# The last block's attention: channel-wise head sums, earlier normalisation, an out-projection begun beside the last head

## The chip, the cores and the metric

The kernel runs on one core of one Trainium2 chip. The metric is the device time of one execution in microseconds (us). A core has five engines with a queue of instructions each, which run their own queue strictly in order and wait for each other by semaphores: PE (TensorE: matrix products and transposes, results in the eight banks of PSUM), DVE (VectorE), ACT (ScalarE), POOL (GpSimd) and SP (here: issues the DMAs).

## The reference

Four stages follow one another on x of shape (4, 512, 512), each added to x: a top-k mask, a small attention, a GRU over 512 steps, and a diffusion-transformer block. Only the last block is touched. It runs with 16 heads of 128 channels (`INNER` = 2048), 512 tokens and 512 channels of x:

```
x1 = ln(x) * (1 + scale1) + shift1
q, k, v = split(x1 @ qkv_w + qkv_b)                  # 16 heads of 128
attn = softmax(q @ k.T * 128 ** -0.5)                # per head, 512 x 512
x = x + gate1 * ((attn @ v) as 2048 columns @ out_w + out_b)
x2 = ln(x) * (1 + scale2) + shift2
x = x + gate2 * (gelu(x2 @ ffn_w1 + ffn_b1) @ ffn_w2 + ffn_b2)
```

## The kernel before

**Layout and precision.** Tokens are cut into four tiles t of 128 rows (`TT` = 4). Every fp32 operand of a product is held as a high and a low fp16 half, and `products` issues three matmuls (high*high, high*low, low*high) for one product. `dit_phase` loops over the four batches on every engine (three in a hardware loop, the last one written out). One batch goes through: values V for all heads, then 16 heads of attention, then the out-projection with the second layer norm, then the two MLP products.

**One head.** `Heads.run` writes the order. A head has four steps, one for each tile t of queries. In a step PE issues, in order: the scores of tile t (three matmuls 128x512 into the bank S[t % 2], L1807), half of a q or k projection for the next head (six matmuls 128x512, `project`), the four fp32 transposes of the probabilities of the tile before (`pe_turn`, L679), and the values product of the tile three steps back (`pe_values`: the turned probabilities stand in the array, V passes, 12 matmuls of 128 columns). A matmul appears in the rows with the lines 583 to 585 of `products`.

**DVE in a step** issues: at t = 1 and 3 a `take` (low half of the next head's q or k, L2190), then the row maximum of the scores (`dve_max`, L709), the scaled bias from it (L715), the reciprocal of the row sum of the tile two steps back (L720), the low half of that tile's turned probabilities (L723), and for the tile three steps back the output, PSUM times the reciprocal into `O` (`dve_out`, L729, 128x128). **ACT** issues the high halves (`take` L2081, `act_copy` L703) and the exponential with its row sum (`act_exp`, L697, followed by an instruction that reads the accumulator). The softmax's division stands in `dve_out`, after the values product.

**After the heads.** `O` holds rows of tokens; the out-projection contracts over channels, so `turn_heads` transposes it, 16 blocks for each tile (L1978), ACT and DVE split the result into halves (`high_heads` L2100, `low_heads` L2209), and `project_out(t, heads)` adds up 48 matmuls for tile t. `add_attention` (L2216 to L2231) gates, adds and normalises a tile on DVE, `turn_tile` (L1996) transposes it, `modulated_tile` makes the MLP's input, and `hidden` begins the MLP on three of the four tiles.

**Weights.** SP loads q and k weights of head h into slot h % 2 (`load_qk`, 512 KB) when that slot's head has been projected. The MLP's first weights `w_1` (4096 KB) overwrite those of V when V is summed.

Of the kernel before, what the change touches and what calls it, by code (L numbers as in the profile page):

```python
# [61 lines left out]
def at(i, n=1):  # L62
    return bass.ds(i, n)
# [563 lines left out]
class Heads:  # L627
# [104 lines left out]
    def run(self, eng, heads, first_unit, current, turn, done, beside=None, turn_lag=1, done_lag=None, tail=1,  # L732
# [31 lines left out]
        for more in range(self.lag):  # L764
            for stage, lag in stages:
                if more < lag:
                    stage(heads - 1, TT + more - lag, end + more - lag)

# [980 lines left out]
def dit_phase(nc, const, a, store, mod, region, given, first_loaded, gates_dram, x_in, out):  # L1749
# [5 lines left out]
    with ExitStack() as ctx:  # L1755
# [3 lines left out]
        big = m.sb("big", [P, TT, INNER])  # L1759
        O = big  # L1760
        A = big[:, :, 0:D]
        xn = big[:, :, D:2 * D]
        y32 = big[:, :, 2 * D:3 * D]
        V = m.sb("V", [P, 2, TT, INNER], F16)
        hid = V[:].rearrange("p e t n -> p e (t n)").rearrange("p e (f t) -> p e f t", f=FT)
        qk = m.sb("qk", [P, 2, 2, 2, T], F16)
        oT = [[V[:, e, slot, :].rearrange("p (h q) -> p h q", h=H) for e in range(2)] for slot in range(2)]
# [20 lines left out]
        tile_bank = [bank[6], bank[7], bank[0], bank[1]]  # L1788
# [6 lines left out]
         qk_sum, qk_hi, qk_lo, o_turned, oh_ready, ol_ready, att_sum, att_gated, a_ready, x_again, hid_sum, hid_ready,  # L1795
# [5 lines left out]
             "o_turned oh_ready ol_ready att_sum att_gated a_ready x_again hid_sum hid_ready hh_ready hl_ready "  # L1801
# [3 lines left out]
        def scores(pe, s, h, t):  # L1805
            for (qe, ke) in ((0, 0), (0, 1), (1, 0)):
                mm = pe.matmul(s, qk[:, hs.parity, 0, qe, t * P:(t + 1) * P], qk[:, hs.parity, 1, ke, :],  # L1807
                               start=(qe + ke == 0), stop=(qe == 1))
            return mm

        hs = Heads(
            m, S=[bank[0][:], bank[1][:]], PT=[bank[2][:], bank[3][:]], O=[bank[4][:, 0:DH], bank[5][:, 0:DH]],
            ident=const["ident"][:], scores=scores,
            values=lambda h, s: (V[:, 0, s, at(h * DH, DH)], V[:, 1, s, at(h * DH, DH)]),
            out=lambda h, t: O[:, t, at(h * DH, DH)],
            scale=UNSCALE * UNSCALE * float(DH) ** -0.5, lag=3)
# [10 lines left out]
        def _(sp):  # L1827
# [10 lines left out]
            def batch(b, more):  # L1838
# [8 lines left out]
                load_qk(1, 1)  # L1847
                sp.wait_ge(v_sum, (b + 1) * (TT * C))
# [6 lines left out]
                with sp.Fori(0, (H - 2) // 2) as pair:  # L1855
# [48 lines left out]
        def _(pe):  # L1904
# [23 lines left out]
            def batch(b, more):  # L1928
# [29 lines left out]
                def current(h, t, u):  # L1958
                    if t == 0:
                        pe.wait_ge(qk_lo, b * (2 * H) + h * 2 + 2)  # L1960
                    hs.pe_scores(pe, h, t, u)

                def beside(h, t, left):
                    if t < 3 and left >= 1:
                        project(h + 1, (t + 1) // 2, 1 - hs.parity, hs.nth[0], (t + 1) % 2)
                    if t == 3 and left >= 2:
                        pe.wait_ge(qk_lo, b * (2 * H) + h * 2 + 3)
                        project(h + 2, 0, hs.parity, hs.nth[1], 0)

                hs.run(pe, H, b * (H * TT), current, lambda h, t, u: hs.pe_turn(pe, t, u),  # L1970
                       lambda h, t, u: hs.pe_values(pe, h, t, u), beside, tail=3)

                def turn_heads(t):
                    for q in range(4):
                        if t >= 1:
                            pe.wait_ge(ol_ready, b * (4 * TT) + 4 * (t - 1) + q + 1)
                        for h in range(4):
                            mm = pe.transpose(bank[q][:, h * P:(h + 1) * P],  # L1978
                                              O[:, t, (4 * q + h) * P:(4 * q + h + 1) * P], const["ident"][:])
                        mm.then_inc(o_turned, 1)  # L1980

                def project_out(t, heads):
                    if heads[0] == 0:
                        pe.wait_ge(ol_ready, b * (4 * TT) + 4 * t + 4)
                        pe.wait_ge(att_gated, b * TT + t + 1)
                    for h in heads:
                        mm = products(pe, work[t % 2][:], (oT[t % 2][0][:, h, :], oT[t % 2][1][:, h, :]),
                                      (w_out[:, 0, h, :], w_out[:, 1, h, :]), h == 0, h == H - 1)
                    if heads[-1] == H - 1:
                        mm.then_inc(att_sum, 1)  # L1990

# [9 lines left out]
                pe.wait_ge(hs.out_copied, (b + 1) * (H * TT) + hs.CREDIT)  # L2001
                pe.wait_ge(wo_loaded, (b + 1) * 16)
                turn_heads(0)
                turn_heads(1)
                project_out(0, range(H))
                for t in range(1, TT):
                    if t + 1 < TT:
                        turn_heads(t + 1)
                    project_out(t, low_heads)
                    turn_tile(t - 1)  # L2010
                    project_out(t, high_heads)
# [46 lines left out]
        def _(act):  # L2058
# [12 lines left out]
            def batch(b, more):  # L2071
# [15 lines left out]
                def before(h, t, left):  # L2087
                    if t in (1, 3) and left:
                        take(h + 1, t // 2, 1 - hs.parity)

                hs.run(act, H, b * (H * TT), lambda h, t, u: hs.act_exp(act, t, u),
                       lambda h, t, u: hs.act_copy(act, t, u), lambda h, t, u: None, before=before, tail=3)
                act.preload_act_table(ACT.Sqrt)

                def high_heads(t):
                    for q in range(4):
                        act.wait_ge(o_turned, b * (4 * TT) + 4 * t + q + 1)
                        if t >= 2:
                            act.wait_ge(att_sum, b * TT + t - 1)
                        act.activation(oT[t % 2][0][:, 4 * q:4 * q + 4, :].rearrange("p h q -> p (h q)"),  # L2100
                                       bank[q][:], ACT.Copy, scale=XS * UNSCALE).then_inc(oh_ready, 1)
# [8 lines left out]

                high_heads(0)
                high_heads(1)
                for t in range(TT):
                    tile_root(t)
                    if t + 2 < TT:
                        high_heads(t + 2)
                    if t == TT - 1:
                        act.preload_act_table(ACT.Gelu)
                    tile_high(t)
# [10 lines left out]
                if more:  # L2130
                    parts_of_rows(b + 1)

# [5 lines left out]
        def _(dve):  # L2138
# [41 lines left out]
            def batch(b, more):  # L2180
# [16 lines left out]
                def before(h, t, left):  # L2197
                    if t in (1, 3) and left:
                        take(h + 1, t // 2, 1 - hs.parity)

                hs.run(dve, H, b * (H * TT), lambda h, t, u: hs.dve_max(dve, t, u),
                       lambda h, t, u: hs.dve_copy(dve, t, u), lambda h, t, u: hs.dve_out(dve, h, t, u),
                       turn_lag=2, before=before, tail=3)

                def low_heads(t):
                    for q in range(4):
                        dve.wait_ge(oh_ready, b * (4 * TT) + 4 * t + q + 1)
# [160 lines left out]
```

## Time and profile before

| | us |
|---|---|
| median of 3 runs | 4035.68 (4032.46 to 4038.71) |
| the profiled execution | 4039.63 |
| its span, first to last instruction | 4037.8 |
| PE busy | 3698.8 (92%) |
| DVE busy | 2725.4 (67%) |
| ACT busy | 2164.3 (54%) |

The block that is changed fills the last 1520 us of the span, four batches of about 379 us. A row's duration runs from the start to the last write of an instruction; the next one of the same engine can start earlier. So the distance of two starts tells what an instruction costs its engine, and the duration what its reader waits for.

### The profile page before, as it was taken

The page shows a single profiled execution, that of the slowest core. Times are in us where ns is not written, and L with a number is a line of the kernel's source. Part 1 is how long each engine was busy: PE and PEld are TensorE (multiplying, and loading weights), DVE is VectorE, ACT ScalarE, POOL GpSimd, SP SyncE. Part 2 cuts the span into 40 slices and gives each one's busy share as a digit, 9 for nine tenths or more (in the row PEclk, how much of TensorE's full clock was granted, in tenths as well). Part 3 has the DMA queues.
Part 4 walks back from the last instruction along what each step waited for, and adds up shares of the span by engine and source line. Part 5 has one row for each costly group of instructions (what it writes and reads, how often), then busy time and mean ns, then how long its engine had stood idle before and what let it go on. Part 6 is the DMA issues. An engine that isn't in the chain of part 4 may idle for free. (4 is left out here: it accounts for less than half of the span.)

```text
span 4037.8 us, 176331 instructions
## 1 busy us (share of the span) xinstructions
PE 3698.8 (92%) x69596; PEld 2779.1 (69%) x69596; DVE 2725.4 (67%) x10590; ACT 2164.3 (54%) x7481; POOL 480.0 (12%) x415
## 2 busy tenths in 40 slices
PE   3368888879999999999999998999999999999999
PEld 2235555554699999999999996565456546654664
DVE  8868788786677777777777776475367536753763
ACT  7538678667755555555555553453245325532542
POOL 1107356354000000000000000000100100010001
PEclk9989999999755555555555556999999999999999
DMA  2113133231000000000000003211221131023102
GB/s 84 50 51 112 51 92 99 59 121 32 4 6 6 6 6 6 6 6 6 6 6 6 6 6 138 78 47 43 111 89 37 42 153 57 27 84 125 42 16 94
DMA packets 114477, 203.42 MB, mean 50 GB/s; under 512 B 44140, under 2 KB 76908, under 8 KB 111992
## 3 DMA queue, kind: packets, MB, share of 16 engines
q1 hardware_dynamic: 114296, 201.00, 14.9%
q8 instruction: 114, 1.87, 0.2%
q14 instruction: 67, 0.55, 0.0%
HBM read 160.05 MB, written 32.52 MB: 48 GB/s over the span
## 5 line engine op out<-in xcount | busy, mean ns | idle before, releaser
L1565 PE MATMUL gru_sum_n<-gru_state_parts,w_hh_hi 128*128 128x8 f16 x8192 | 499.6, 174 | 0.0
L1555 PE MATMUL gru_sum_n<-gru_state_parts,w_hh_lo 128*128 128x4 f16 x8192 | 488.9, 168 | 0.0
L1555 PEld LDWEIGHTS gru_sum_n<-gru_state_parts,w_hh_lo 128*128 128x128 f16 x8192 | 376.5, 104 | 0.0
L1565 PEld LDWEIGHTS gru_sum_n<-gru_state_parts,w_hh_hi 128*128 128x128 f16 x8192 | 376.5, 104 | 0.0
L697 ACT ACTIVATE dit_prob<-dit_bank,dit_head_nbias 128x512 f32<-128x512 f32 x256 | 175.9, 687 | 351.9 <-DVE dit_head_nbias L715 351.5
L1698 DVE TENSOR_TENSOR_SCAN gru_n_in<-gru_reset_gate,gru_sum_n 128x32 f32<-128x32 f32 x1024 | 225.6, 220 | 54.8
L1555 PE MATMUL gru_sum_rb<-gru_state_parts,w_hh_lo 128*128 128x4 f16 x4096 | 261.2, 168 | 0.0
L1645 ACT ACTIVATE gru_reset_gate<-gru_r_in 128x8 f32<-128x8 f32 x512 | 111.1, 217 | 268.4 <-DVE gru_r_in L1694 268.4
L1565 PE MATMUL gru_sum_ra<-gru_state_parts,w_hh_hi 128*128 128x8 f16 x4096 | 254.1, 169 | 0.0
L1565 PE MATMUL gru_sum_za<-gru_state_parts,w_hh_hi 128*128 128x8 f16 x4096 | 254.1, 169 | 0.0
L1565 PE MATMUL gru_sum_zb<-gru_state_parts,w_hh_hi 128*128 128x8 f16 x4096 | 254.1, 169 | 0.0
L1555 PE MATMUL gru_sum_ra<-gru_state_parts,w_hh_lo 128*128 128x4 f16 x4096 | 252.1, 166 | 0.0
L1555 PE MATMUL gru_sum_zb<-gru_state_parts,w_hh_lo 128*128 128x4 f16 x4096 | 252.1, 166 | 0.0
L1555 PE MATMUL gru_sum_za<-gru_state_parts,w_hh_lo 128*128 128x4 f16 x4096 | 252.1, 166 | 0.0
L1694 DVE TENSOR_REDUCE gru_r_in<-gru_sum_ra 128x8 f32<-128x16 f32 x512 | 89.3, 174 | 236.4 <-PE gru_sum_ra L1565 236.4
L1661 ACT ACTIVATE gru_hist<-gru_state 128x16 f32 x512 | 118.6, 232 | 237.9 <-DVE gru_state L1698 237.9
L1698 DVE TENSOR_TENSOR_SCAN gru_state_parts<-gru_keep_gate,gru_new_and_old 128x24 f16<-128x24 f32 x1024 | 212.4, 207 | 45.7
L1889 POOL TENSOR_TENSOR dit_gated_bias<-dit_gates,dit_bias_rows 128x1024 f32<-128x1024 f32 x4 | 9.4, 2346 | 1821.8 <-DVE dit_bias_rows L2177 1555.6
L679 PE MATMUL small_bank<-ident,small_prob 128*128 128x128 f32 x1024 | 167.9, 288 | 55.3 <-DVE small_turned L806 39.2
L1807 PE MATMUL dit_bank<-dit_qk 128*128 128x512 f16 x768 | 207.6, 379 | 1.3 <-DVE dit_qk L2190 1.3
L800 ACT ACTIVATE small_prob<-small_bank,small_head_nmax 128x512 f32<-128x512 f32 x256 | 176.2, 690 | 55.5 <-DVE small_head_nmax L709 51.6
L583 PE MATMUL dit_bank<-dit_yh,dit_w_qk 128*128 128x512 f16 x512 | 194.4, 380 | 6.6 <-DMA dit_w_qk<-w_qk_parts 6.6
(343 smaller groups left out, 12404.2 us busy)
## 6 DMA issues: line engine op xcount, KB each, us to landing
dit_w_qk<-w_qk_parts SPq DMA_DIRECT2D x64, 512.0 KB, 3.6
room<-w_parts SPq DMA_DIRECT2D x8, 4096.0 KB, 12.3
room<-w_v_parts SPq DMA_DIRECT2D x5, 4096.0 KB, 12.2
room<-w_out_parts SPq DMA_DIRECT2D x4, 4096.0 KB, 15.4
small_given_w<-in_L_cond_qkv_w SPq DMA_DIRECT2D x48, 256.0 KB, 3.1
w_qk_parts<-small_parts_w SPq DMA_DIRECT2D x32, 256.0 KB, 2.1
small_given_w<-in_L_cond_ffn_w SPq DMA_DIRECT2D x32, 256.0 KB, 3.7
w_parts<-small_parts_w SPq DMA_DIRECT2D x32, 256.0 KB, 2.4
```

Source lines behind the costliest of these rows:

```text
L583: pe.matmul(out, lh, rh, start=start, stop=False)
L679: mm = pe.transpose(self.PT[t % 2][:, s * P:(s + 1) * P], self.prob[:, t % 2, s * P:(s + 1) * P], self.ident)
L697: act.activation(self.prob[:, t % 2, :], self.S[t % 2], ACT.Exp, bias=bias[:, t:t + 1], scale=self.scale, accum_out=self.rsum[:, t:t + 1]) ...
L800: act.activation(self.prob[:, t % 2, :], self.S[t % 2], ACT.Exp, bias=self.nmax[:, t:t + 1])\
L1555: mm = pe.matmul(columns[:, j, 0], w_hh[1][:, k, c:c + P], parts[:, par, 0, k, :, LAST], start=opens, stop=False, skip_group_check=True)
L1565: mm = pe.matmul(columns[:, j], w_hh[0][:, k, c:c + P], parts[:, par, :, k, :, LAST], start=opens, stop=False, skip_group_check=True)
L1645: act.activation(reset[:, A, :, GATED], r_in[:, A], ACT.Sigmoid, scale=1.0 / GS).then_inc(r_a, 1)
L1661: act.activation(hist[:, :, :, at(i)].rearrange("p f b o -> p f (b o)"), state[:, 1 - par, :, :, LAST], ACT.Copy).then_inc(kept, 1)
L1694: return dve.tensor_reduce(out, columns.rearrange("p (f e b) -> p f b e", e=2, b=B), AX.X, ALU.add)
L1698: return dve.tensor_tensor_scan(line(out), line(factor), line(term), 0.0, ALU.mult, ALU.add)
L1807: mm = pe.matmul(s, qk[:, hs.parity, 0, qe, t * P:(t + 1) * P], qk[:, hs.parity, 1, ke, :], start=(qe + ke == 0), stop=(qe == 1))
L1889: pool.tensor_tensor(gb[:], gates[:], rows[:], ALU.mult).then_inc(gated, 1)
```

## The change

**Heads.** A new class `TurnedHeads` replaces `Heads` in this block. The division moves: `dve_norm` waits for the exponential of the same tile, takes the reciprocal, and multiplies the whole 128x512 tile of probabilities in place, before PE transposes it. V now stands in the array and the turned probabilities of all four tiles pass, so one matmul makes 512 columns (all tokens of the head) with channels on the partitions: `pe_values` issues three matmuls for each of four blocks s, up to five steps later. `dve_out` and the new `act_out` write the two fp16 halves of a head once for each head into `oT` ("heads_T"), in the form in which the out-projection needs it.

**After the heads.** `turn_heads`, `high_heads` and `low_heads` are gone. `project_out` has four banks of its own (`att_bank`); 12 heads of its tile 0 and the first of tile 1 are put beside the last head (and 9 matmuls beside the last step of head 14), in the place of projections that this head doesn't have.

**Memory and loads.** The 32 KB tile `big` is gone; A, xn and y32 lie in V, the MLP's `hid` in `oT`, and ACT waits at the batch's end for the last reader of A. The loads of heads 2 and 3 are issued before that of `w_1`.

```diff
+class TurnedHeads:
+    LEVEL = 4096.0
...
+    def pe_turn(self, pe, h, t, parity):
+        u = self.unit(h, t)
+        pe.wait_ge(self.normed, u + 3)
...
+    def pe_values(self, pe, h, s, parity):
...
+        mm = products(pe, self.O[parity], self.values(h, s),
+                      (self.turned[:, parity, 0, s, :], self.turned[:, parity, 1, s, :]), s == 0, s == TT - 1)
...
+    def act_out(self, act, h, s, parity):
+        if s == TT - 1:
+            act.wait_ge(self.head_summed, self.nth_head(h) + 3)
+            act.activation(self.out(h, 0), self.O[parity], ACT.Copy, scale=self.out_scale).then_inc(self.out_hi, 1)
...
+    def dve_norm(self, dve, h, t, parity):
+        u = self.unit(h, t)
+        dve.wait_ge(self.exp_done, u + 1)
+        dve.reciprocal(self.rinv[:, t:t + 1], self.rsum[:, t:t + 1]).then_inc(self.rinv_ready, 1)
+        dve.wait_ge(self.rinv_ready, u + 1)
+        dve.tensor_scalar(self.prob[:, t % 2, :], self.prob[:, t % 2, :], self.rinv[:, t:t + 1], self.LEVEL, ALU.mult,
+                          ALU.mult).then_inc(self.normed, 1)
...
+    def dve_out(self, dve, h, s, parity):
+        if s == TT - 1:
+            dve.wait_ge(self.out_hi, self.nth_head(h) + 1)
+            dve.scalar_tensor_tensor(out=self.out(h, 1), in0=self.O[parity], scalar=self.out_scale, in1=self.out(h, 0),
+                                     op0=ALU.mult, op1=ALU.subtract).then_inc(self.out_lo, 1)
...
 # SP
                 load_qk(1, 1)
+                for parity in range(2):
+                    sp.wait_ge(qk_sum, b * (2 * H) + (parity * 2 + 2))
+                    load_qk(2 + parity, parity)
                 sp.wait_ge(v_sum, (b + 1) * (TT * C))
                 sp.dma_start(w_1, store.w1).then_inc(w1_loaded, 16)
...
 # PE
+                    elif t == 3 and hs.left == 1:
+                        pe.wait_ge(wo_loaded, (b + 1) * 16)
+                        pe.wait_ge(qk_lo, b * (2 * H) + 2 * H - 1)
+                        project_out(0, range(0, 3))
+                    else:
+                        project_out((t + 1) // 4, range(3 * ((t + 1) % 4), 3 * ((t + 1) % 4) + 3))
+                def first_rows_out():
+                    project_out(0, range(H - 4, H - 2))
+                    project_out(1, range(3, 6))
+                hs.run(pe, H, b, ((scores_of, 0), (beside, 0), (hs.pe_turn, 1), (hs.pe_values, 5)), first_rows_out)
...
-                turn_heads(0)
-                turn_heads(1)
-                project_out(0, range(H))
...
+                project_out(0, range(H - 2, H - 1))
+                project_out(1, range(6, H - 1))
+                project_out(0, range(H - 1, H))
+                project_out(1, range(H - 1, H))
+                project_out(2, low_heads)
+                turn_tile(0)
...
 # ACT
+                hs.run(act, H, b, ((take_next, 0), (hs.act_out, 6), (hs.act_exp, 0), (hs.act_copy, 1)))
 # DVE
+                hs.run(dve, H, b, ((hs.dve_copy, 2), (next_keys, 0), (hs.dve_max, 0), (next_queries, 0), (hs.dve_norm, 0),
+                                   (hs.dve_out, 6)))
```

DVE, two steps in the middle of a head (t = 2 and t = 3 of the two-head loop), before; `dit_exp_done` is ACT's exponential, here that of two steps back, and the semaphore of the `take` is printed by the name of an earlier holder:

```order
L709 TENSOR_REDUCE dit_head_nmax<-dit_bank 128x1 [waits dit_scores_ready]
L715 TENSOR_SCALAR dit_head_nbias<-dit_head_nmax 128x1 [waits dit_max_raw]
L720 RECIPROCAL dit_head_rinv<-dit_head_rsum 128x1 [waits dit_exp_done]
L723 TENSOR_TENSOR dit_turned<-dit_bank,dit_turned 128x512 [waits dit_copied_by_act]
L727 REGISTER_ALU
L729 ISA [waits dit_rinv_ready,dit_pv_ready]
L729 TENSOR_SCALAR dit_big<-dit_bank,dit_head_rinv 128x128
L2189 REGISTER_ALU
L2190 ISA [waits edge_ties_counted]
L2190 SCALAR_TENSOR_TENSOR dit_qk<-dit_bank,dit_qk_b,dit_qk 128x512
```

The same place after the change, where `dit_exp_done` is that of the tile whose maximum stands two rows above:

```order
L866 TENSOR_REDUCE dit_head_nmax<-dit_bank 128x1 [waits dit_scores_ready]
L868 TENSOR_SCALAR dit_head_nbias<-dit_head_nmax 128x1 [waits dit_max_raw]
L874 RECIPROCAL dit_head_rinv<-dit_head_rsum 128x1 [waits dit_exp_done]
L876 TENSOR_SCALAR dit_prob<-dit_prob,dit_head_rinv 128x512 [waits dit_rinv_ready]
L881 REGISTER_ALU
L882 TENSOR_TENSOR dit_turned<-dit_bank,dit_turned 128x4x128 [waits dit_turned_hi]
L2336 REGISTER_ALU
L2337 ISA [waits edge_ties_counted]
L2337 SCALAR_TENSOR_TENSOR dit_qk<-dit_bank,dit_qk_b,dit_qk 128x512
```

What moved: the four small outputs of a head are gone, a 128x512 multiplication has come, and it and the reciprocal stand behind a wait for the exponential of the same step.

PE, one step of the last head after the change (names: `dit_heads_T` is `oT`, `room` the out-projection's weights):

```order
L1960 MATMUL dit_bank<-dit_qk 128x512 x3
L2115 REGISTER_ALU
L583 MATMUL dit_bank<-room,dit_heads_T 128x512
L584 MATMUL dit_bank<-room,dit_heads_T 128x512
L585 MATMUL dit_bank<-room,dit_heads_T 128x512
...
L826 MATMUL dit_bank<-ident,dit_prob 128x128 x4
L583 MATMUL dit_bank<-dit_turned,dit_V 128x512
L584 MATMUL dit_bank<-dit_turned,dit_V 128x512
L585 MATMUL dit_bank<-dit_turned,dit_V 128x512
```

What moved: nine matmuls of the out-projection (three of them shown) stand between the scores and the transposes, where this head had nothing before.

## Rows read from the trace of the kernel before

**Rows 1.** Windows: stretch; busy (count) of PE, PEld, DVE, ACT, POOL; PEclk; DMA share; GB/s.
```profile
2640.40:2664.80 24.40, 24.40 (x204) 16.16 (x202) 17.47 (x45) 12.88 (x30) 0.00 (x0) 1.00 0.14 43
...
2567.50:2761.50 194.00, 189.93 (x1570) 125.96 (x1570) 137.74 (x350) 102.97 (x223) 0.00 (x0) 1.00 0.16 53
2946.80:3140.90 194.10, 189.88 (x1571) 125.87 (x1571) 137.77 (x350) 102.97 (x223) 0.00 (x0) 1.00 0.16 53
3326.10:3522.20 196.10, 191.56 (x1570) 127.09 (x1570) 137.75 (x350) 102.98 (x223) 0.00 (x0) 0.99 0.16 52
3706.50:3898.30 191.80, 189.70 (x1570) 125.98 (x1570) 137.66 (x350) 102.86 (x223) 0.00 (x0) 1.00 0.15 48
...
3336.00:3340.00 4.00, 3.96 (x21) 2.80 (x22) 0.38 (x1) 1.13 (x3) 0.00 (x0) 0.59 0.09 35
```

**Rows 2.** Timeline of PE, one step: start, us, engine, line, operation, tiles, count.
```profile
2640.43 0.81 PE L1807 MATMUL dit_bank<-dit_qk 128*128 128x512 f16 x3
...
2642.37 0.60 PE L679 MATMUL dit_bank<-ident,dit_prob 128*128 128x128 f32 x4
2642.81 0.22 PE L583 MATMUL dit_bank<-dit_V,dit_turned 128*128 x1
```

**Rows 3.** Timeline of PE from the last head's end to the MLP, first batch.
```profile
2761.55 4.52 PE L1978 MATMUL dit_bank<-ident,dit_big 128*128 128x128 f32 x32 [0.44 <-DVE dit_big L729]
...
2812.15 0.33 PE L583 MATMUL dit_bank<-dit_yh,room 128*128 128x384 f16 x1
```

**Rows 4.** Waits of PE: line, waited for, us in total, times, longest.
```profile
PE dit_bank L583 <- DMA dit_w_qk<-w_qk_parts: 6.6, 3, 2.5
```

**Rows 5.** Timelines of DVE and ACT: the loop's turn, a step, the last head.
```profile
2604.15 0.35 DVE L729 TENSOR_SCALAR dit_big<-dit_bank,dit_head_rinv 128x128 f32 x1 [0.32 <-PE dit_bank L585]
2604.69 0.69 DVE L709 TENSOR_REDUCE dit_head_nmax<-dit_bank 128x1 f32<-128x512 f32 x1 [0.19 <-PE dit_bank L1807]
...
2644.32 0.75 DVE L2190 SCALAR_TENSOR_TENSOR dit_qk<-dit_bank,dit_qk_b,dit_qk 128x512 f16<-128x512 f32 x1
2644.99 0.68 DVE L709 TENSOR_REDUCE dit_head_nmax<-dit_bank 128x1 f32<-128x512 f32 x1
2645.70 0.15 DVE L715 TENSOR_SCALAR dit_head_nbias<-dit_head_nmax 128x1 f32<-128x1 f32 x1
...
2645.89 0.69 ACT L697 ACTIVATE dit_prob<-dit_bank,dit_head_nbias 128x512 f32<-128x512 f32 x1 [1.71 <-DVE dit_head_nbias L715]
2646.48 0.19 ACT L697 ACTIVATION_READ_ACCUMULATOR dit_prob<-dit_bank,dit_head_nbias 128x1 f32 x1
...
2749.41 0.67 DVE L723 TENSOR_TENSOR dit_turned<-dit_bank,dit_turned 128x512 f16<-128x512 f32 x1
2750.00 0.34 DVE L729 TENSOR_SCALAR dit_big<-dit_bank,dit_head_rinv 128x128 f32<-128x128 f32 x1
2750.26 0.68 DVE L709 TENSOR_REDUCE dit_head_nmax<-dit_bank 128x1 f32<-128x512 f32 x1
```

**Rows 6.** Timeline of ACT and DVE in the small attention: DVE behind an accumulator.
```profile
265.27 0.19 ACT L1043 ACTIVATION_READ_ACCUMULATOR small_tmp<-X  x1
...
265.49 0.17 DVE L1136 TENSOR_SCALAR small_ss<-small_ss 128x4 f32<-128x4 f32 x1 [6.52 <-ACT small_tmp L1043]
```

**Rows 7.** Timeline of DVE in `add_attention`.
```profile
2779.50 0.16 DVE L2229 RECIPROCAL dit_rstd<-dit_rstd 128x1 f32<-128x1 f32 x1 [0.27 <-ACT dit_rstd L2105]
2779.70 0.55 DVE L2231 TENSOR_SCALAR dit_big<-dit_big,dit_mv,dit_rstd 128x512 f32<-128x512 f32 x1
2780.16 2.48 DVE L2209 SCALAR_TENSOR_TENSOR dit_V<-dit_bank,dit_V 128x512 f16<-128x512 f32 x4
```

**Rows 8.** Groups by line and shape: busy us, mean ns of one, idle before.
```profile
L2161 DVE TENSOR_SCALAR dit_big<-dit_bank,dit_mod 128x512 f32<-128x512 f32 x16 | 11.8, 802 | 2.4 <-PE dit_bank L1910 2.4
...
L2216 DVE SCALAR_TENSOR_TENSOR dit_big<-dit_bank,dit_gates 128x512 f32<-128x512 f32 x16 | 11.1, 691 | 63.4 <-PE dit_bank L585 63.4
L411 DVE SCALAR_TENSOR_TENSOR room<-room,edge_rscale,given_x 128x512 f32<-128x512 f32 x16 | 11.0, 747 | 0.1
```

More of the change, by code:

```diff
@@ L1847, in batch @@
                 load_qk(1, 1)
+                for parity in range(2):
+                    sp.wait_ge(qk_sum, b * (2 * H) + (parity * 2 + 2))
+                    load_qk(2 + parity, parity)
                 sp.wait_ge(v_sum, (b + 1) * (TT * C))
@@ L1854, in batch @@
                       .then_inc(x_loaded, 16)
[L1855 removed]
+                with sp.Fori(1, (H - 2) // 2) as pair:
                     for parity in range(2):
@@ L1956, in batch @@
                 project(1, 0, 1, 1, 0)
[L1958 to L1980, printed above, removed]
                 def project_out(t, heads):
-                    if heads[0] == 0:
-                        pe.wait_ge(ol_ready, b * (4 * TT) + 4 * t + 4)
-                        pe.wait_ge(att_gated, b * TT + t + 1)
+                    pe.wait_ge(hs.out_lo, b * H + heads[-1] + 3)
                     for h in heads:
-                        mm = products(pe, work[t % 2][:], (oT[t % 2][0][:, h, :], oT[t % 2][1][:, h, :]),
+                        left = lambda e: oT[:, e, h, t * P:(t + 1) * P]
+                        mm = products(pe, att_bank[t][:], (left(0), left(1)),
                                       (w_out[:, 0, h, :], w_out[:, 1, h, :]), h == 0, h == H - 1)
@@ L2085, in batch, with take_next @@
                 take(0, 1, 0, bank[2:4])
[L2087 to L2092, printed above, removed]
-                act.preload_act_table(ACT.Sqrt)
[L2095 to L2101, printed above, removed]
+                def take_next(act, h, t, parity):
+                    if t in (1, 3) and hs.left:
+                        take(h + 1, t // 2, 1 - parity)
+                hs.run(act, H, b, ((take_next, 0), (hs.act_out, 6), (hs.act_exp, 0), (hs.act_copy, 1)))
+                act.preload_act_table(ACT.Sqrt)
                 def tile_root(t):
@@ L2109, in tile_high @@
                     act.activation(columns(yh, t), tile_y32[t % 2], ACT.Copy).then_inc(tile_yh, 1)
[L2111 to L2119, printed above, removed]
+                tile_root(0)
+                tile_root(1)
+                tile_high(0)
+                tile_root(2)
+                tile_high(1)
+                tile_high(2)
+                tile_root(3)
+                act.preload_act_table(ACT.Gelu)
+                tile_high(3)
                 with act.Fori(0, FT // 4) as g:
@@ L2195, in batch, with next_keys, next_queries @@
                 take(0, 1, 0, bank[2:4])
[L2197 to L2207, printed above, removed]
-                        part = lambda e: oT[t % 2][e][:, 4 * q:4 * q + 4, :].rearrange("p h q -> p (h q)")
-                        dve.scalar_tensor_tensor(out=part(1), in0=bank[q][:], scalar=XS * UNSCALE, in1=part(0),
-                                                 op0=ALU.mult, op1=ALU.subtract).then_inc(ol_ready, 1)
+                def next_keys(dve, h, t, parity):
+                    if t == 3 and hs.left:
+                        take(h + 1, 1, 1 - parity)
+                def next_queries(dve, h, t, parity):
+                    if t == 1 and hs.left:
+                        take(h + 1, 0, 1 - parity)
+                hs.run(dve, H, b, ((hs.dve_copy, 2), (next_keys, 0), (hs.dve_max, 0), (next_queries, 0), (hs.dve_norm, 0),
+                                   (hs.dve_out, 6)))
                 def add_attention(t):
```

168 lines of the change are left out of this document (135 added, 33 removed).

## The prediction

> **What bounds the kernel now.** I read the windows of the block's stages first. In the middle of the heads PE is busy for all of the time, at full clock, and eight steps take 24.40 us, so 3.05 us a step and 12.20 a head; DVE is busy for 17.47 of them [rows 1]. PE's timeline of one step then gives the parts: three score and six projection matmuls 1.94 us (0.216 each), four transposes 0.44, and what is left of 3.05 for the 12 values matmuls, 0.67 [rows 2]. So PE bounds the heads, and an engine beside it has 3.05 us a step before it shows.
>
> From a batch's first scores to its first transpose of `O` the four batches take 194.0, 194.1, 196.1 and 191.8 us, mean 194.0 [rows 1]; from there to the MLP's first matmul it is 2812.15 - 2761.55 = 50.6 [rows 3]. Together 244.6 us a batch. Of this stretch PE's own work is: 546 matmuls 128x512 of scores and projections (64 x 3 and 59 x 6) 117.9, values 64 x 0.67 = 42.6, probabilities turned 64 x 0.44 = 28.2, `O` turned 64 x 0.136 = 8.7 (32 of them lead the next row by 4.36, with the wait for their copies far below it), out-projection 192 x 0.216 = 41.5, three tiles turned 1.3: 240.2. The remaining 4.4 us are waits. Half are those for q and k weights: 6.6 us in three of the batches [rows 4], and behind the longest, 2.5 us in batch three, the granted clock was 0.59 in the next 4 us [rows 1], near the lower of its two levels (1.2 of 2.4 GHz). The fourth batch has none, and 8.7 us over it in the other three sum to 2.2 a batch. The other half stands at the heads' end, waits like the 0.44 shown [rows 3].
>
> **What goes.** (a) Turning `O`, 8.7 us of PE a batch, and the copies around it. (b) Values: 12 matmuls of 512 columns a head replace 48 of 128, 12 x 0.216 = 2.59 against 2.68; 1.1 us a batch. (c) The wait for weights: heads 2 and 3 are asked for ahead of `w_1`, which has 200 us until it is read; 2.2 a batch. (d) The waits at the heads' end, 2.2: PE now has out-projection there. Head 15's own tail, from its last sums through ACT's and DVE's copies of 0.6 and 0.7 us, is covered by 30 matmuls of tiles 0 and 1, 6.5 us; `turn_tile(0)` by 24 of tile 2 (5.2 us) and three of tile 1, against 3.7 us of `add_attention`. PE's work in the stretch becomes 930 matmuls x 0.216 = 200.9, and 28.2 and 1.3 of transposes: 230.4 us.
>
> **What comes.** On DVE the division moves ahead of the transposes, and DVE must wait in its queue for the exponential of the step that it is in. Queued behind that wait are the multiplication, which PE's transposes wait for, and the next copy and maximum. So ACT's exponential, beside DVE until now, enters a serial chain, and one step of DVE is: maximum to bias 0.71, bias to exponential 0.19, exponential to its accumulator 0.59, accumulator 0.19 [rows 5], accumulator's end to DVE 0.03 [rows 6], reciprocal to the next operation 0.20 [rows 7], the multiplication N, copy to the next operation 0.59 [rows 5]. That is 2.50 + N.
>
> The trace has no such multiplication. The nearest is L2231, the same operation and shape with two per-partition operands, 0.55 us and 0.46 from start to start [rows 7]; the new one has one of them and a constant. L2161 with two against L2216 with none is 802 to 691 ns, 55 ns for each [rows 8]. So I take 0.49 and N = 0.40. The ends: 0.26, start to start of a multiplication by one per-partition operand 128 wide [rows 5], and 0.66, the 747 ns of a pass over SBUF with one such operand less the same 0.09 [rows 8]. Nothing in the rows lets it be below zero.
>
> With N = 0.40 a step is 2.90, under PE's 3.03. But a head adds the keys' `take` at t = 3 (0.67, [rows 5]) and the head's output at t = 1 (0.60, as the four of L2209 in 2.48, [rows 7]). The queries' `take` at t = 1 lies in the 1.00 us between bias and reciprocal and is hidden. A head of DVE is 4 x 2.90 + 1.27 = 12.87. PE's is 48 x 0.216 + 4 x 0.44 = 12.13. PE can run only about 1.4 us ahead of the maximum, so over a head it takes DVE's pace and stalls 0.74 us. In 15 heads that is 11.1 us. Where the two-head loop turns back, DVE's next operation came 0.54 us after the start of the last one [rows 5]; behind a multiplication of 0.40 that is up to 0.14 more, six times: 0.8. The last head has nine out-projection matmuls a step in the place of six: 3.68 us, PE's again, no stall. ACT in a step has exponential 0.68, copy 0.50, at t = 1 a `take` 0.6 and the new output 0.5: 2.3 us, hidden.
>
> **The sum.** 230.4 + 11.9 = 242.3 us a batch against 244.6: 2.3 less, 9.2 in four batches, from 4039.6 to 4030.4 for an execution like the profiled one. That one lies 3.9 above the median, and the lower clock of batch three (about 2 us) may not be in the median run; then 2 us less is won there. 4035.7 - 9.2 = 4026.5, with half or more of the 2 us taken back: **4028 us**. Below 4027.6 or above 4043.8 I call it faster or slower (0.2%, about what a measurement of this kernel tells from no change). A gain of 14.2 us a batch is all but spent on a new stall of 11.9, and each 0.01 us of N is 0.01 x 4 x 15 x 4 = 2.4 us. With N = 0.46, L2231's own, stalls are 15.5 a batch and the time 4042.
>
> **Rivals.**
> 1. A short multiplication. With N = 0.26 a step is 2.76, a head 12.31, the stall 0.18: 3.5 us a batch with the loop's turns, 10.7 less than before, 4036 - 43 = 3993. For it: the operation has a constant and works in place. Against it: the 512-wide row is 0.55. The Trainium skill's page "VectorE: DVE Perf Modes" (section on the TRN2 errata) gives a pass SBUF to SBUF as 58 cycles and one for every two fp32 elements here; by it L2231 would take an estimated 0.33 us, and this rival would be the forecast. The trace disagrees: 0.55 [rows 7].
> 2. The other side, slower: the in-place multiplication runs at one element a cycle, 0.747 us, N = 0.66. A step is 3.16, a head 13.91, stalls 27.5 a batch, 13.3 more than before: 4036 + 53 = 4089. It decides from N = 0.48 on. For it: other fp32 passes over SBUF take this long [rows 8]; against it: L2231, also from fp32 SBUF to fp32 SBUF, doesn't.
> 3. The clock falls in the new stalls. After 2.5 us of waiting it stood at 0.59 for some 4 us [rows 1, 4], which cost 2.0 us more than in the batches with waits of about 2 us. If one of two heads paid that, 30 x 2.0 = 60 us: 4088. Against it: the waits at the heads' end, 0.44 us the one shown [rows 3], lie in windows with a clock of 1.00 [rows 1]. On the side of the rival is the Trainium skill's page "TensorE: Matmul & The Clock Gate" (section on a second failure mode), which tells of a kernel whose short idles between groups of matmuls moved the clock up and down; no row here shows that.
> 4. The change of loads does nothing (the weights still collide with another transfer): 8.7 us stay, 4037, no change. Against it: the fourth batch, which loads no next x beside them, has no wait.
>
> **Chances.** Forecast 0.66 (own range 4014 to 4044, N from 0.35 to 0.47), rival 1 0.12 (half of it above 4004, N from 0.30 to 0.35), rival 2 0.10, rival 3 0.04, rival 4 0.08. Within the forecast half lies below 4027.6 and hardly a tenth above 4043.8. Faster: 0.33 + 0.12 = 0.45. Slower: 0.05 + 0.14 = 0.19. No change: 0.36. The range of 4004 to 4050 leaves out half of rival 1 and rivals 2 and 3, together 0.20.
>
> **What would show it.** In the middle of the heads PE's busy share falls from all of the time to about 94%, its waits name the new multiplication (at the transposes), and two heads take 25.7 to 26 us instead of 24.4; DVE waits for the exponential in every step; the multiplication's row reads 0.49 us. From the last transposes of probabilities to the MLP PE has no wait over 0.3 us, and the first two heads no wait for q and k weights. Wrong: two heads still at 24.3 (the chain isn't serial, some 45 us faster), or at 27 and more, or a granted clock below 1.00 in the heads.

## The result and the profile after

| | before | after |
|---|---|---|
| median, 14 runs each (us) | 4033.84 | 4026.56 |
| ratio, 95% interval | | 0.9981 [0.9973, 0.9989] |
| the profiled execution (us) | 4039.63 | 4030.28 |
| its span (us) | 4037.8 | 4028.5 |
| PE, DVE, ACT busy (us) | 3698.8, 2725.4, 2164.3 | 3681.6, 2772.9, 2152.2 |

The changed kernel is 7.3 us faster, 0.19%, just inside the 0.2% that was called no change. 4028 was forecast, 7.7 us below the 4035.7 of before; the medians of 14 runs lie 1.8 and 1.4 us below these two figures. Against the limit as it was written in microseconds, 4027.6, the median is 1 us on the other side.

The windows of the changed kernel, against [rows 1] and [rows 3]. Columns: stretch, length, busy (count) of PE, PEld, DVE, ACT, POOL, the granted clock, DMA share, GB/s. The first four go in each batch from the first scores to the last transposes of probabilities, the fifth holds two heads, the last goes from those transposes to the MLP's first matmul.

```profile
2566.00:2772.65 206.65, 201.13 (x1024) 101.22 (x1025) 156.39 (x363) 105.04 (x235) 0.00 (x0) 1.00 0.18 61
2943.53:3150.32 206.79, 201.14 (x1023) 101.10 (x1024) 156.41 (x363) 105.04 (x235) 0.00 (x0) 1.00 0.18 61
3320.99:3527.62 206.63, 201.14 (x1023) 101.22 (x1024) 156.40 (x363) 105.03 (x235) 0.00 (x0) 1.00 0.18 61
3697.75:3903.19 205.44, 200.81 (x1023) 101.49 (x1024) 156.38 (x363) 104.94 (x235) 0.00 (x0) 1.00 0.17 56
2640.00:2665.88 25.88, 25.13 (x129) 12.57 (x128) 19.83 (x47) 13.42 (x30) 0.00 (x0) 1.00 0.13 41
2772.65:2809.23 36.58, 36.54 (x177) 17.25 (x176) 17.84 (x40) 5.58 (x10) 0.00 (x0) 1.00 0.00 1
```

With 36.58, 36.59, 36.59 and 36.49 us behind the last transposes, the four batches take 243.23, 243.38, 243.22 and 241.93 us from the first scores to the MLP, mean 242.9; before they took 244.6. The clock is 1.00 in all of them. The heads got longer and what follows them got shorter. PE's list of waits has none behind the last head; in the heads PE has many short ones. The waits of PE in the whole block (us in total, times, longest) no longer hold the weights of [rows 4], and the multiplication and the keys' `take` (L2337) have come:

```profile
PE dit_bank L826 <- DVE dit_prob L876: 8.6, 32, 0.3
PE dit_bank L583 <- issue: 3.7, 17, 0.5
PE dit_bank L1960 <- DVE dit_qk L2337: 3.6, 8, 0.6
```

DVE's timeline of a step in the middle of a head, to be held against [rows 5], shows the serial chain: maximum, bias, 0.85 us of waiting for the exponential, reciprocal, multiplication, copy, next maximum.

```profile
2629.93 0.68 DVE L866 TENSOR_REDUCE dit_head_nmax<-dit_bank 128x1 f32<-128x512 f32 x1
2630.64 0.15 DVE L868 TENSOR_SCALAR dit_head_nbias<-dit_head_nmax 128x1 f32<-128x1 f32 x1
2631.64 0.16 DVE L874 RECIPROCAL dit_head_rinv<-dit_head_rsum 128x1 f32<-128x1 f32 x1 [0.85 <-ACT dit_prob L847]
2631.84 0.49 DVE L876 TENSOR_SCALAR dit_prob<-dit_prob,dit_head_rinv 128x512 f32<-128x512 f32 x1
2632.24 0.68 DVE L882 TENSOR_TENSOR dit_turned<-dit_bank,dit_turned 128x512 f16<-128x512 f32 x1
2632.84 0.68 DVE L866 TENSOR_REDUCE dit_head_nmax<-dit_bank 128x1 f32<-128x512 f32 x1
```

ACT's timeline of the same step: the exponential starts 0.19 behind the bias and its accumulator is read 0.58 later.

```profile
2630.83 0.69 ACT L847 ACTIVATE dit_prob<-dit_bank,dit_head_nbias 128x512 f32<-128x512 f32 x1 [1.65 <-DVE dit_head_nbias L868]
2631.41 0.19 ACT L847 ACTIVATION_READ_ACCUMULATOR dit_prob<-dit_bank,dit_head_nbias 128x1 f32 x1
```

From maximum to maximum it is 2.91 us, forecast 2.90, and the multiplication takes 0.49 and 0.40 from start to start, as assumed. The same two operations where the two-head loop turns back are 0.61 to 0.65 apart, here 0.62:

```profile
2641.84 0.49 DVE L876 TENSOR_SCALAR dit_prob<-dit_prob,dit_head_rinv 128x512 f32<-128x512 f32 x1
2642.46 0.69 DVE L882 TENSOR_TENSOR dit_turned<-dit_bank,dit_turned 128x512 f16<-128x512 f32 x1
```

Over the whole block the groups (busy us, mean ns of one | idle time before) say the same: 256 multiplications of 487 ns, and 167 us that DVE stands before its reciprocals.

```profile
L876 DVE TENSOR_SCALAR dit_prob<-dit_prob,dit_head_rinv 128x512 f32<-128x512 f32 x256 | 124.6, 487 | 9.0
...
L874 DVE RECIPROCAL dit_head_rinv<-dit_head_rsum 128x1 f32<-128x1 f32 x256 | 41.8, 163 | 167.9 <-ACT dit_prob L847 166.6
```

The three theories that the expectations below name: **A**, DVE's serial chain sets the pace of the heads; **B**, the multiplication costs by loading DVE or SBUF, wherever it stands; **C**, what counts is the path of one tile from its scores to its transposes.

### The profile page after: what moved, and what is told of

It reads as the page before. It is cut to its first block and busy times, and to the rows that moved or that the text cites. A ratio compares the mean times of both kernels' runs of the same rounds, so it can differ in the third digit from the quotient of the medians.

```text
span 4028.5 us, 170329 instructions
## 1 busy us (share of the span) xinstructions
PE 3681.6 (91%) x67036; PEld 2638.3 (65%) x67036; DVE 2772.9 (69%) x10590; ACT 2152.2 (53%) x7481; POOL 480.6 (12%) x415
```

## The experiments

All are edits of the changed kernel, but the first. "Head" is the distance of the first score matmuls of two successive heads in the middle of a batch (mean of two heads in the first batch; in brackets the fourth batch); "stage" is the time from first scores to MLP in the first batch. Both are taken from the one profiled execution of each version. The ratio is to runs of the kernel before that were made along with each version, so that equal ratios can stand beside medians that differ by 1.7 us.

| | median us | ratio to before | head | stage |
|---|---|---|---|---|
| before | 4034 | 1 | 12.20 (12.20) | 244.6 |
| changed | 4026.56 | 0.9981 [0.9973, 0.9989] | 13.03 (12.93) | 243.2 |
| 1 loads alone | 4025.58 | 0.9979 [0.9970, 0.9988] | 12.20 (12.20) | 242.5 |
| 2 old loads | 4029.70 | 0.9988 [0.9979, 0.9997] | 13.03 (12.93) | 243.6 |
| 3 keys in the wait | 3996.20 | 0.9905 [0.9890, 0.9921] | 12.37 (12.28) | 235.5 |
| 4 output in the wait | 3997.84 | 0.9910 [0.9895, 0.9925] | 12.43 (12.34) | 236.2 |
| 5 both in the wait | 3985.42 | 0.9883 [0.9868, 0.9898] | 12.11 (12.11) | 232.2 |
| 6 multiplication a step later | 4000.91 | 0.9918 [0.9904, 0.9932] | 12.32 (12.32) | 236.5 |
| 7 one more, in the chain | 4095.84 | 1.0157 [1.0141, 1.0172] | 14.11 (14.11) | 260.3 |
| 8 one more, in the wait | 4027.76 | 0.9986 [0.9977, 0.9995] | 13.04 (13.00) | 243.3 |
| 9 out-projection after the heads | 4072.02 | 1.0097 [1.0082, 1.0113] | 13.03 (12.93) | 253.6 |
| 10 both in the wait, old loads | 3987.07 | 0.9883 [0.9868, 0.9898] | 12.11 (12.11) | 232.9 |
| 11 multiplication behind the next maximum | 4035.92 | 1.0006 [0.9997, 1.0015] | 12.91 (12.90) | 245.3 |
| 12 as 5, first keys early | 3987.19 | 0.9887 [0.9872, 0.9902] | 12.11 (12.11) | 232.8 |

**1 and 2. The loads.** The first is the kernel before with this, the second the changed kernel without it:

```diff
+                for parity in range(2):
+                    sp.wait_ge(qk_sum, b * (2 * H) + (parity * 2 + 2))
+                    load_qk(2 + parity, parity)
                 sp.wait_ge(v_sum, (b + 1) * (TT * C))
                 sp.dma_start(w_1, store.w1).then_inc(w1_loaded, 16)
...
-                with sp.Fori(0, (H - 2) // 2) as pair:
+                with sp.Fori(1, (H - 2) // 2) as pair:
```

> The kernel before, with only the loads of heads 2 and 3 asked for ahead of w_1. If those three waits (6.6 us in all) and the lower clock behind the longest cost the program what the first heads show (11.92, 12.04 and 14.04 us in batches one to three, 9.76 in the fourth, which has no wait), this is worth 2.2 + 2.3 + 4.3 = 8.8 us, or 6.8 where the clock doesn't fall: 0.9978 to 0.9983 of before, about 4026. If the weights only collide with another transfer, nothing: 1.000.

> The changed kernel with the loads of heads 2 and 3 back behind w_1. Theory (DVE's serial chain sets the pace of the heads, 12.92 us each, PE's own work is 12.13): a wait of PE of 2.2 us in the second head reaches DVE, since PE can run ahead of it by one step only, and comes nearly whole: 6 to 9 us more than the changed kernel, about 4034, so equal to before. Rival: PE waits 0.8 us in every head anyway and makes the time up there: 0 to 2 us more, about 4027.

Alone the loads are worth 8.5 us: no wait of PE for q and k weights is left, the first head takes 9.76 us in every batch, and the stage 242.46 or 242.47 in all four. So rival 4 of the prediction is out, and the smallest part of the change gives as much as the whole of it. All the rest together moves nothing that these runs can tell (4026.56 against 4025.58).

In the changed kernel the same edit is worth 3.1 us. Its waits with the old loads are as long as ever:

```profile
PE dit_bank L583 <- DMA dit_w_qk<-w_qk_parts: 7.5, 4, 2.3
PE dit_bank L826 <- DVE dit_prob L876: 6.9, 25, 0.3
PE dit_bank L1960 <- DVE dit_qk L2334: 1.3, 4, 0.3
```

But the first two heads grow from 9.81 + 12.72 to 11.48 + 11.46 us only: where PE has waited for weights it waits less for DVE, for the multiplication 6.9 us in place of 8.6 and for the keys' `take` (L2334 here) 1.3 in place of 3.6. Only the third batch shows the wait (12.75 + 11.92), and there it is the clock: behind a wait of 2.27 us PE was granted 0.50, the lower of its two levels, in the third batch, and 1.00 in the first behind one of 2.21. The windows behind the two waits:

```profile
3333.00:3336.00 3.00, 3.00 (x11) 1.64 (x10) 0.91 (x4) 1.03 (x3) 0.00 (x0) 0.50 0.03 8
2577.00:2581.00 4.00, 4.00 (x23) 2.31 (x23) 2.77 (x7) 1.39 (x4) 0.00 (x0) 1.00 0.07 24
```

I expected most of the wait to come through; the rival's figure was nearer. The two halves of the change, 8.5 us for the loads and 4.4 for all the rest, are 7 us together and not 13; by the four stages of the profiled executions 8.7, 4.3 and 6.8.

**3, 4 and 5. The same instructions in another place.** DVE's order of stages:

```diff
-                hs.run(dve, H, b, ((hs.dve_copy, 2), (next_keys, 0), (hs.dve_max, 0), (next_queries, 0), (hs.dve_norm, 0),
-                                   (hs.dve_out, 6)))
+                hs.run(dve, H, b, ((hs.dve_copy, 2), (hs.dve_max, 0), (next_queries, 0), (next_keys, 0), (hs.dve_out, 7),
+                                   (hs.dve_norm, 0)))
```

The third moves `next_keys` alone, the fourth `dve_out` alone, the fifth is as shown.

> The changed kernel with one instruction of each head moved on DVE: the low half of the next head's keys (L2337 at t = 3) stands behind the step's maximum, in the wait for the exponential (0.84 us), instead of ahead of it. No work goes. Theory A (DVE's serial chain sets the pace): a head falls by the 0.67 us from 12.92 to about 12.25, in 14 heads of four batches 37 us: about 3989 (3984 to 3995). Theory B (the multiplication costs by loading DVE or SBUF, not by its place in a chain): no change, 4026. Theory C (what counts is the path of one tile from its scores to its transposes): the keys stand in that path too, so as A.

> The changed kernel with the head's output on DVE (L888) moved from the end of step t = 1, behind the multiplication, into the wait for the exponential of step t = 2. No work goes. Theory A (DVE's serial chain sets the pace): a head falls by 0.60 to about 12.32, in 14 heads of four batches 34 us: about 3993 (3988 to 3999). Theory B (load, not place): 4026. Theory C (the path of one tile from its scores to its transposes): L888 stands behind the multiplication and is in no tile's path, moved ahead of the multiplication it is in one, but within its wait: 4026 or a little more.

> The changed kernel with both instructions moved, the keys behind the maximum at t = 3 and the output into the wait for the exponential at t = 2. Theory A (DVE's serial chain): a head of DVE is 4 x 2.91 = 11.64 us, with the loop's turn 11.75, below PE's 12.13, so PE bounds the heads again and the two gains (30 and 29 us alone) don't add up: heads of 12.13, PE's 230.4 us a batch and little more, 4026 - 50 = 3976 where no stall stays, 3986 where the first heads and the loop's turns keep some. If the gains add, 3968. If something that neither moves holds PE (the path of one tile), heads stay at 12.3 and the time near 3995.

Not one instruction goes, and the time falls by 30, 29 and 41 us. In the fourth batch, where no loop's turn blurs it, a head loses 0.65 and 0.59 us in the third and the fourth, close to the 0.67 and 0.60 that the two instructions take of DVE. B is out by both. C is out by the fourth: the output stood in no tile's path. DVE's timeline with both moved shows the output in the place of the wait, and the reciprocal 1.00 us behind the bias as before:

```profile
2640.03 0.15 DVE L868 TENSOR_SCALAR dit_head_nbias<-dit_head_nmax 128x1 f32<-128x1 f32 x1
2640.36 0.69 DVE L888 SCALAR_TENSOR_TENSOR dit_heads_T<-dit_bank,dit_heads_T 128x512 f32 x1 [0.17 <-issue]
2641.03 0.16 DVE L874 RECIPROCAL dit_head_rinv<-dit_head_rsum 128x1 f32<-128x1 f32 x1
```

The two gains don't add (41, not 59), since PE bounds then: its windows are full, two heads in 24.22 us, and a batch's stage has 230.51 us of PE, against 230.4 in the prediction's account.

```profile
2640.00:2664.22 24.22, 24.22 (x130) 13.14 (x129) 20.88 (x46) 14.24 (x30) 0.00 (x0) 1.00 0.14 43
2561.40:2793.50 232.10, 230.51 (x1198) 121.91 (x1198) 180.37 (x402) 115.88 (x245) 0.00 (x0) 1.00 0.16 54
```

Each single gain fell short of the expected 37 and 34 us, in part because the first two heads, which are not yet in the loop's rhythm, gain next to nothing (22.44 and 22.54 us, 22.53 in the changed kernel). The third, the fourth and the fifth all beat both kernels; the fifth has the lowest time of all versions here.

**6 and 11. Taking the exponential out of the chain.**

```diff
 # 6
-                hs.run(dve, H, b, ((hs.dve_copy, 2), (next_keys, 0), (hs.dve_max, 0), (next_queries, 0), (hs.dve_norm, 0),
-                                   (hs.dve_out, 6)))
+                hs.run(dve, H, b, ((hs.dve_norm, 1), (hs.dve_copy, 3), (next_keys, 0), (hs.dve_max, 0), (next_queries, 0),
+                                   (hs.dve_out, 7)))
 # PE: (hs.pe_turn, 2), (hs.pe_values, 6); ACT: (hs.act_out, 7), (hs.act_copy, 2)
 # 11
+                hs.run(dve, H, b, ((hs.dve_copy, 3), (next_keys, 0), (hs.dve_max, 0), (hs.dve_norm, 1), (next_queries, 0),
+                                   (hs.dve_out, 8)))
 # PE: (hs.pe_turn, 2), (hs.pe_values, 7); ACT: (hs.act_out, 8), (hs.act_copy, 2)
```

> The changed kernel with the multiplication one step later, at the head of DVE's next step (its exponential is then long done), and what follows it (transposes, copies, values) one step later too. All of DVE's instructions are kept. Theory A (the serial chain through the exponential is what bounds): DVE has no wait in series any more, 12.92 - 4 x 0.85 = 9.5 us of work a head, PE bounds at 12.13: 3976 to 3988, and about as much as moving keys and output. Rival (the multiplication's own 0.40 us a step, or its load, is what costs): no change, 4026. Against A could stand that ACT's exponential then waits for the transposes of the tile two back (two buffers of probabilities), which gives steps of 3.1 to 3.2 and about 4000 to 4020.

The sixth was designed wrongly. DVE's timeline has the same order as the changed kernel, only cut at another place: the multiplication of a tile at the head of the next step still follows the maximum of its own tile, with the same wait.

```profile
2634.38 0.68 DVE L866 TENSOR_REDUCE dit_head_nmax<-dit_bank 128x1 f32<-128x512 f32 x1
2635.10 0.15 DVE L868 TENSOR_SCALAR dit_head_nbias<-dit_head_nmax 128x1 f32<-128x1 f32 x1
2636.10 0.16 DVE L874 RECIPROCAL dit_head_rinv<-dit_head_rsum 128x1 f32<-128x1 f32 x1 [0.84 <-ACT dit_prob L847]
2636.30 0.48 DVE L876 TENSOR_SCALAR dit_prob<-dit_prob,dit_head_rinv 128x512 f32<-128x512 f32 x1
```

All that moved in DVE's order is the output, which now stands in the wait. So on DVE it is the fourth experiment again, and its head is 12.32, for 12.32 to 12.34 there where no loop turns back. The two-head loop now turns back just ahead of a wait, and no batch shows the turn.

> The changed kernel with the multiplication of a tile behind the next tile's maximum and bias; transposes and ACT's copy one step later, DVE's copy too, values and output two steps later. Here, unlike in the version with the multiplication at the head of the step, a maximum stands between two waits for exponentials, so the exponential is out of DVE's serial chain. Theory A: what is left is 4 x (0.71 + 0.19 + 0.20 + 0.40 + 0.59) + 0.67 + 0.67 + 0.60 = 10.3 us a head, PE bounds at 12.11: 3976 to 3990; with a new wait of the exponential for the transposes two tiles back (two buffers) up to 12.3 a head, 4000. Rival (the multiplication's own time costs, not the wait): 4026.

The eleventh does take the exponential out of DVE's order: the reciprocals have no wait. But heads take 12.90 us. DVE now waits for ACT's copy, and ACT's exponential for PE's transposes (the group of the reciprocals, waits of DVE, waits of ACT):

```profile
L874 DVE RECIPROCAL dit_head_rinv<-dit_head_rsum 128x1 f32<-128x1 f32 x256 | 39.2, 153 | 0.0
```

```profile
DVE dit_turned L882 <- ACT dit_turned L855: 186.6, 200, 2.8
```

```profile
ACT dit_prob L847 <- PE dit_bank L826: 326.8, 188, 2.5
```

One wait has made room for another: with two buffers of probabilities the exponential of a tile needs the transposes two tiles back, and these now come a step later. I had named this wait and priced it at 12.3 a head; it was 12.9. So A's claim that the wait is what costs isn't shown by this run; it rests on 3, 4, 5, 7 and 8.

**7 and 8. One more multiplication.** A new tile `spare` and, at t = 0, 2 and 3, one more operation of the multiplication's form; its place is behind `dve_norm` in the seventh and ahead of it in the eighth.

```diff
+    def dve_spare(self, dve, h, t, parity):
+        if t != 1:
+            dve.wait_ge(self.spare_ready, self.nth_head(h) * 3 + (0, 0, 1, 2)[t] + 1)
+            dve.tensor_scalar(self.spare[:], self.spare[:], self.spare[:, 0:1], self.LEVEL, ALU.mult,
+                              ALU.mult).then_inc(self.spare_ready, 1)
```

> The changed kernel with one more multiplication of a 128x512 tile in SBUF, whose result nobody reads, on DVE at t = 0, 2 and 3, behind the step's own multiplication. It is in no tile's path from scores to transposes. Theory A (DVE's serial chain): 3 x 0.40 = 1.2 us a head, heads of 14.1, in 12 to 14 heads of four batches 58 to 67 us: 4085 to 4094. Theory C (a tile's path): 4027 to 4035.

> The same multiplication at t = 0, 2 and 3, but ahead of the reciprocal, in the wait for the exponential (0.85 us). Theory A: 0.40 us fits in the wait, no change, 4026 to 4030. Theory B (load on DVE or SBUF counts): as much as the same instruction costs in the chain, 4085 or so.

In the chain it costs 69 us, in the wait 1 us, within what these runs can tell. DVE's timeline of the seventh (L885 is the multiplication, L891 the copy) and then of the eighth (L883 the reciprocal):

```profile
2633.99 0.49 DVE L885 TENSOR_SCALAR dit_prob<-dit_prob,dit_head_rinv 128x512 f32<-128x512 f32 x1
2634.39 0.48 DVE L877 TENSOR_SCALAR dit_spare<-dit_spare 128x512 f32<-128x512 f32 x1
2634.78 0.68 DVE L891 TENSOR_TENSOR dit_turned<-dit_bank,dit_turned 128x512 f16<-128x512 f32 x1
```

```profile
2637.19 0.15 DVE L871 TENSOR_SCALAR dit_head_nbias<-dit_head_nmax 128x1 f32<-128x1 f32 x1
2637.29 0.49 DVE L877 TENSOR_SCALAR dit_spare<-dit_spare 128x512 f32<-128x512 f32 x1
2638.19 0.17 DVE L883 RECIPROCAL dit_head_rinv<-dit_head_rsum 128x1 f32<-128x1 f32 x1 [0.41 <-ACT dit_prob L850]
```

The wait before the reciprocal falls from 0.85 to 0.41 and the reciprocal still starts 1.00 us behind the bias. The same 0.40 us of work is free in one place and 14.11 - 12.93 = 1.18 us a head, three times 0.39, in the other.

**9. The out-projection after the heads.**

```diff
-                    elif t == 3 and hs.left == 1:
-                        pe.wait_ge(wo_loaded, (b + 1) * 16)
-                        pe.wait_ge(qk_lo, b * (2 * H) + 2 * H - 1)
-                        project_out(0, range(0, 3))
-                    else:
-                        project_out((t + 1) // 4, range(3 * ((t + 1) % 4), 3 * ((t + 1) % 4) + 3))
...
+                pe.wait_ge(wo_loaded, (b + 1) * 16)
+                project_out(0, range(H - 1))
+                project_out(1, range(H - 1))
```

> The changed kernel with nothing of the out-projection beside the last heads: PE begins tiles 0 and 1 when all heads are summed. Theory A (DVE's chain is 2.91 us a step in the last head too, PE's own work in such a step is then 0.65 + 0.44 + 0.65 = 1.74): PE stalls 1.17 us in four steps, 4.7, and the copies of the last tile have no cover, 1.5 more: 6 us a batch, 25 in all, about 4051 (4044 to 4058). Rival (it is the same work of PE in another place): 4027.

It costs 45 us, and the changed kernel would be slower than before without this part (1.0097). PE's timeline of the last head, first batch: scores, and then nothing until DVE's multiplication lets it transpose.

```profile
2753.94 0.82 PE L1960 MATMUL dit_bank<-dit_qk 128*128 128x512 f16 x3
2756.26 0.66 PE L826 MATMUL dit_bank<-ident,dit_prob 128*128 128x128 f32 x4 [1.50 <-DVE dit_prob L876]
...
2765.60 0.66 PE L826 MATMUL dit_bank<-ident,dit_prob 128*128 128x128 f32 x4 [1.56 <-DVE dit_prob L876]
...
2768.52 0.66 PE L826 MATMUL dit_bank<-ident,dit_prob 128*128 128x128 f32 x4 [1.61 <-DVE dit_prob L876]
```

The stages grew by 10.4, 11.9, 12.0 and 11.3 us, where I had 6. The six stalls are 0.7 to 1.6 us each and cost 8.4 by the distances of the matmuls' starts. Another 1.5 come from nine matmuls beside head 14's last step that I had overlooked: put behind the heads they take 1.9, and when they leave the interval falls by 0.44 only (13.29 to 12.85). That is 9.9 of the first batch's 10.4; the rest isn't accounted for. And in three of the batches, not in the first, the clock fell behind the stalls, here in the second: first the window of the matmuls behind the last head, then that of the head.

```profile
3157.40:3161.80 4.40, 3.42 (x10) 1.04 (x8) 1.34 (x2) 1.05 (x2) 0.00 (x0) 0.62 0.00 0
3144.00:3157.00 13.00, 7.77 (x41) 4.00 (x42) 9.34 (x23) 5.56 (x14) 0.00 (x0) 1.00 0.00 0
```

PE was busy for 7.77 of 13 us at a clock of 1.00, and then got 0.62, near the lower of the two levels, with matmuls 0.43 us apart in place of 0.22.

**10 and 12. Limits of the fifth.** The tenth is the fifth with the old loads; the twelfth is the fifth with this:

```diff
+                def first_keys(dve, h, t, parity):
+                    if t == 3 and hs.left == H - 1:
+                        take(h + 1, 1, 1 - parity)
...
-                hs.run(dve, H, b, ((hs.dve_copy, 2), (hs.dve_max, 0), (next_queries, 0), (next_keys, 0), (hs.dve_out, 7),
+                hs.run(dve, H, b, ((hs.dve_copy, 2), (first_keys, 0), (hs.dve_max, 0), (next_queries, 0), (next_keys, 0), (hs.dve_out, 7),
```

> Keys and output in the wait for the exponential (3985 us) with the loads of heads 2 and 3 back behind w_1. In the changed kernel this order of loads cost 3 us, in the kernel before 8.5. Theory: a wait of PE is made up only where PE waits for DVE anyway; here PE bounds the heads, so it costs the whole again: 3992 to 3995. Rival (the changed kernel hides the loads for another reason, its place in the queue): 3 us, 3988.

> Keys and output in the wait for the exponential, but in the first head of a batch the keys ahead of the maximum as in the changed kernel. There the next scores waited for the keys: the first two heads took 10.64 and 11.80 us in the place of 9.81 and a full 12.11. Theory (DVE has time before the maximum in the first head, where there is nothing to copy): 9.8 and 12.1, so 0.5 us a batch, 2 us in all, 3983. Rival (the second head gives it back whole): no change, 3985.

Both missed, and the rivals' figures were nearer. With the old loads the waits were there,

```profile
PE dit_bank L583 <- DMA dit_w_qk<-w_qk_parts: 7.7, 4, 2.4
```

but the ratio is the same 0.9883, and in the profiled executions the first two heads grew by 0.8, 2.5 and 1.1 us in the first three batches, 4.4 of 7.7: in those heads PE of the fifth waits for the keys anyway, 1.39 us ahead of the second head. The 2.5 again belong to a lower clock:

```profile
2941.00:2944.00 3.00, 3.00 (x11) 1.64 (x10) 1.13 (x3) 0.60 (x2) 0.00 (x0) 0.50 0.04 12
```

The medians, 1.7 us apart, don't settle whether the loads count here; that is left open. In the twelfth the first head went to 9.82 as expected and the second from 11.80 to 13.28: it gives back more than it won.

## Why the prediction was right

**What bounds the heads.** Right: PE before (12.20), DVE's serial chain after. Forecast 12.87 us a head and PE's 12.13; measured 12.92, and 12.11 when the chain is relieved (5). Moves within DVE's order (3, 4) and one instruction in two places (7, 8) show that it is the chain. That the exponential's wait belongs to it is shown by 8; taking that wait away alone didn't succeed (6, 11).

**The multiplication.** 0.49 us, and 0.40 from start to start, as taken from [rows 7] less one of the 55 ns of [rows 8]. Rivals 1 and 2 needed 0.26 to 0.35 or 0.48 and more. The Trainium skill's page "VectorE: DVE Perf Modes" (section on the TRN2 errata) gives by its table an estimated 0.33 us; the same section says of a longer copy that its fixed term was rather 150 cycles, by which it would be an estimated 0.42. The trace has 0.487.

**The loop's turn.** Forecast 0.14 us six times a batch; measured 0.21 to 0.25 (0.61 to 0.65 against 0.40) five times in each of three batches, and in the fourth batch no such distance is over 0.43. Over the four batches that comes to the 0.8 us a batch that were forecast. The 0.05 by which a head exceeds its 12.87 are 0.75 us in 15 heads, and the stage took 242.9 for a forecast 242.3.

**The last head and what follows.** Its steps are 3.67 us (forecast 3.68) and PE has no wait behind it. But the prediction counted (d) as 2.2 us of waits taken away. Against the new heads the out-projection's part beside the last one is worth 45 us (9): it fills PE in steps that DVE would otherwise set.

**The loads.** 8.5 us alone, as (c) had it; in the changed kernel 3.1. The forecast still came out, because the new stage was summed from its own parts and not from before less its gains.

**PE's share.** 94% was expected in the heads and the window shows 97% (25.13 of 25.88), though two heads lost 25.88 - 24.22 = 1.66 us: a matmul counts as busy until its last write, 0.38 us for a distance of 0.22, and gaps under 0.16 don't show.

**The clock.** Rival 3 was right to be small: stalls of up to 0.6 us in the heads left it at 1.00. It is no empty threat: six of up to 1.6 us in one head brought it down in three batches of four (0.62 in the second, 9), and one of some 2.2 us in one batch of three (0.50, 2 and 10). The Trainium skill's page "TensorE: Matmul & The Clock Gate" (section on a second failure mode) tells of short idles between groups of matmuls that move the clock; the changed kernel's waits didn't, the ninth experiment's did.

**The sum.** Of 9.35 us between the profiled executions the four stages give 6.8 (forecast 9.2), about 1.0 lies between them, and 1.5 ahead of the first scores, 1.35 of it ahead of the block's first matmul, where nothing was changed, so the agreement with 4028 is in part luck.

## What to carry to other kernels

When an engine with time to spare gets a wait for another engine into its queue, add up its chain from wait to wait, not its busy time: here 9.9 us busy a head (19.83 in two) became 12.9. Then look at what else of its work is ready during that wait: two instructions put there, with nothing removed, won 41 us where the whole rewrite had won 7. And try each part of a change alone: here one was worth 8.5 us, and what the others saved on PE went into the stall that they brought.

## What was not expected of the hardware

- The two-head loop's turn costs DVE some 0.22 us inside the hardware loop over the batches and at most 0.03 in the batch that is written out; in the eighth experiment the fourth batch does show heads of 13.07 beside 12.92, and in the sixth no batch shows the turn, which lies ahead of a wait there. Why the first two differ is open.
- Behind a stall the four transposes take 0.66 us in place of 0.60, and the next matmul follows 0.49 us after their start (2756.26 and 2756.75) in place of 0.43.
